# One stage for both attentions and the row phases between them

### What is the reference?

```
x = x + norm(attn0(norm(x)))   # 32 heads of 16, 8 key/value groups, rope, causal, dense + bias
x = x + norm(ffn0(norm(x)))    # router of 64, softmax, top 8: flat * w_sum + w_dense @ expert_bias
x = x + norm(attn1(norm(x)))   # the same shape, another rope, no bias
x = x + norm(moe1(norm(x)))    # 16 experts, top 4 by sigmoid gate, one shared expert, silu(g) * u
```

### What does the change do?

One function, `core_phase`, replaces the two attention stages and the two row phases behind them; `first_phase` keeps the row work ahead of the first attention. An attention is cut into query ranges of 4, 2 and 2 blocks. A set is one group of heads in one range; there are 48 of them. The row work of a range (a section) is laid into the sets of the following ranges, one slot after a score; the sixth section follows the last set. PSUM now holds 3 banks for maxima, 2 for exps, 1 for outputs and 2 for row work; up to the ninth and tenth set the latter two also serve maxima and exps. Queries lie in quarters of 256 tokens. The quotient by the denominator moves from the row phase to each set, the splits of weights into high and low parts from VectorE to GpSimd, and the normalised rows of the shared expert are read back and turned by the expert stage, like the rows of the other experts.

```diff
+QUERIES = [(0, 4), (4, 6), (6, 8)]
+PACKS = [[[(0, 0, 512, 0)], [(3, 384, 128, 0), (1, 128, 384, 128)], [(2, 256, 256, 0)]],
+         [[(kb, 0, 256, 0), (kb + 1, 0, 256, 256)] for kb in (0, 2)] + [[(5, 128, 128, 0), (4, 0, 256, 128)]],
+         [[(kb, 0, 256, 0), (kb + 1, 0, 256, 256)] for kb in (0, 2, 4)] + [[(7, 128, 128, 0), (6, 0, 256, 128)]]]
-P_BUFS = 6
-U_BUFS = 4
-E_BUFS = 3
+P_BUFS, U_BUFS, E_BUFS = 4, 3, 2
+VALUES_AT = ((3, 7, 11), (3, 6, 10), (3, 6, 10, 14))
+EARLY_U, EARLY_E = UNIT0[10], E_AT["score", SCORE0[9]]
+SECTIONS = [Plan((0, 9, 46, 55), FIRST_HOPS, range(0, 4)), Plan((0, 9), FIRST_HOPS, range(4, 6)),
+            Plan((0, 9), FIRST_HOPS, range(6, 8)), Plan((0, 7, 14, 21), LATER_HOPS, range(0, 4)),
+            Plan((0, 7), LATER_HOPS, range(4, 6)), Plan((0, 7), LATER_HOPS, range(6, 8))]
+SPAN = [(SCORE0[9] + 12, SCORE0[20] + 8), (SCORE0[20] + 10, SCORE0[27]), (SCORE0[27] + 2, SCORE0[35] + 8),
+        (SCORE0[35] + 10, SCORE0[41] + 8), (SCORE0[41] + 12, SCORE0[48] - 2)]
+LATER = {"PE": 1, "POOL": 0, "ACT": 1, "DVE": 0, "SP": 1}
+def slot_places():
+    places = [[] for _ in range(SCORE0[-1])]
+    for n, (start, end) in enumerate(SPAN):
+        free = [p for p in range(start, end) if p - SCORE0[set_of(p)] not in VALUES_AT[kind_of(set_of(p))]]
+        for slot in range(SECTIONS[n].slots):
+            places[free[slot * len(free) // SECTIONS[n].slots]].append((n, slot))
+    return places
...
         @block.tensor
+            def score(X, s):
...
+                for kb, q0, w, col in PACKS[c][n]:
+                    k_at, q1 = K_AT + kb * P, q0 + w
+                    while q0 < q1:
+                        to = min(q1, (q0 // QUART + 1) * QUART)
+                        q_at = q0 // QUART * REP * QUART + j * QUART + q0 % QUART
+                        last = nc.tensor.matmul(psE[E_BANK[E_AT["score", k]]][:, col:col + to - q0], stack[rows, slot, k_at:k_at + P],
+                                                stack[rows, slot, q_at:q_at + to - q0], start=True, stop=True)
+                        col, q0 = col + to - q0, to
...
+            for X in range(SETS):
+                c = kind_of(X)
+                for s in range(SCORE0[X + 1] - SCORE0[X]):
+                    p = SCORE0[X] + s
+                    score(X, s)
+                    half = len(PLACES[p + 1]) // 2
+                    ahead(PLACES[p + 1][:half])
+                    if s in VALUES_AT[c] and not (s == VALUES_AT[c][0] and X == 0):
+                        values(valued)
+                        valued += 1
+                    ahead(PLACES[p + 1][half:])
+                    for n, slot in SLOTS_AFTER[p - LATER["PE"]]:
+                        SECTIONS[n].step(slot, parts[n // KINDS])
+            values(valued)
+            for slot in range(SECTIONS[LAST].slots):
+                SECTIONS[LAST].step(slot, parts[1])
...
 def moe_phase(nc, name, const, moe, io, out):
...
+                if exist[0] and shared(v):
+                    if v >= 2:
+                        sp.wait_ge(s_xT, v - 1)
+                    for c in range(2):
+                        at = slice(v * WIDE + c * P, v * WIDE + (c + 1) * P)
+                        sp.dma_start(xg[par][:, c, :], io["rows"][at, :]).then_inc(s_xs[par], 16)
...
-            row_phase(nc, "a0_", const, attn, io, before=0)
-            attention_phase(nc, "b0_", 0, const, attn, io)
-            row_phase(nc, "c0_", const, attn, io, after=0, ffn=True, before=1)
-            attention_phase(nc, "b1_", 1, const, attn, io)
...
-        row_phase(nc, "c1_", const, None, io, after=1, moe=moe)
+            first_phase(nc, "a_", const, v_of, io)
+            core_phase(nc, const, v_of, io, moe)
         moe_phase(nc, "m_", const, moe, io, out)
```

More of the change, by code:

```diff
@@ L76, in apart @@
     engine.nop(nofuse=True)
-def one(ap_of_blocks, i):
-    return ap_of_blocks[:, bass.ds(i, 1), :].rearrange("p a w -> p (a w)")
 class Plan:
[L90 to L109, removed]
@@ L112, with __init__, at @@
-D_HOPS = ["d_divide", "d_high", "d_low", "d_project", "d_project2", "d_stats", "d_rstd", "d_apply", "d_add"]
-F_HOPS = ["f_rstd", "f_apply", "f_turn", "f_take", "f_logits", "f_max", "f_exp", "f_choose", "f_turn_w",
-          "f_mix", "f_sum", "g_rstd", "g_apply", "g_add"]
+    def __init__(self, starts, hops, blocks):
+        self.starts, self.hops, self.blocks = starts, hops, blocks
+        self.slots = starts[-1] + len(hops)
+    def at(self, slot):
+        for i, start in zip(self.blocks, self.starts):
+            if 0 <= slot - start < len(self.hops):
+                yield self.hops[slot - start], i
@@ new lines, in step, with order, adds, rstd_of @@
+    def step(self, slot, parts, oldest_first=True):
+        for hop, i in list(self.at(slot)) if oldest_first else list(self.at(slot))[::-1]:
+            if hop in parts:
+                parts[hop](i)
+    def order(self):
+        return [pair for slot in range(self.slots) for pair in self.at(slot)]
+def adds(m):
+    return 5 * (m // 3) + 2 * (m % 3)
+def rstd_of(pool, nc, n, i, neg_half):
+    pool.wait_ge(n["s_mv"], i + 1)
+    nc.gpsimd.tensor_scalar(n["rstd"][:, i, :], n["mv"][:, i, 1:2], EPS, 1.0, ALU.add, ALU.mult).then_inc(n["s_ve"], 1)
+    pool.wait_ge(n["s_ve"], i + 1)
+    nc.gpsimd.tensor_tensor(n["rstd"][:, i, :], n["rstd"][:, i, :], neg_half[:], ALU.pow).then_inc(n["s_rstd"], 1)
+    pool.wait_ge(n["s_rstd"], i + 1)
+    nc.gpsimd.tensor_scalar(n["shift"][:, i, :], n["mv"][:, i, 0:1], n["rstd"][:, i, :], -1.0, ALU.mult,
+                            ALU.mult).then_inc(n["s_shift"], 1)
@@ L115, with q_part @@
 A_HOPS = ["a_rstd", "a_apply", "a_turn", "a_high", "a_low", "p_q0a", "p_q0b", "p_q1a", "p_q1b", "p_ka", "p_kb", "p_va",
           "p_vb", "r_hi", "r_lo", "r_mid", "r_end"]
-M_HOPS = ["m_rstd", "m_apply", "m_turn", "m_take", "m_logits", "m_exp", "m_choose", "m_count", "m_slot", "m_scatter"]
-def row_phase(nc, name, const, attn, io, after=None, ffn=False, before=None, moe=None):
-    x, ident, identb, ones_row, neg_half = (const[k] for k in ("x", "ident", "identb", "ones_row", "neg_half"))
+def q_part(io, layer, part, quarter, u):
+    return io[f"q_parts{layer}"][part, quarter, u].rearrange("f p t -> p f t")
@@ L124, in row_phase, with k_part, first_phase @@
+def k_part(io, layer, part, quarter):
+    return io[f"k_parts{layer}"][part, :, quarter * QUART:(quarter + 1) * QUART]
+def first_phase(nc, name, const, v_of, io):
+    x, ident, neg_half = (const[k] for k in ("x", "ident", "neg_half"))
+    plan = Plan(range(0, 4 * NB, 4), ["first_stats"] + A_HOPS, range(NB))
     with ExitStack() as ctx:
@@ L126, in row_phase @@
         sem = b.sem
[L127 to L134, removed]
@@ L143, in row_phase @@
[L143 to L164, removed]
@@ L179, in row_phase @@
[L179 to L195, removed]
@@ L234, in row_phase @@
-        sums = []
-        plan.run({h: (lambda i, h=h: sums.append((h, i))) for h in ("d_add", "g_add")})
-        n_first = KC if after is not None else 0
-        split_slot = [-1] * n_first + [(3 + 4 * k if after is not None else k) for k in range(len(splits) - n_first)]
-        assert before is None or max(split_slot) + 1 < plan.slot("p_q0a", 1)
-        def sums_after(stage, i):
-            return sums.index((stage, i)) + 1
+        norm = norm_of(b, "a")
+        s_load = sem("s_load")
@@ new lines, in first_phase @@
+        s_x = [sem(f"s_x{i}") for i in range(NB)]
+        yt = b.sb("yt", [P, H])
+        w_raw = [b.sb(f"w_raw{n}", [P, WCOLS]) for n in range(2)]
+        s_w_raw = [sem(f"s_w_raw{n}") for n in range(2)]
+        wq_hi, wq_lo = b.sb("wq_hi", [P, KC, WCOLS], F32R), b.sb("wq_lo", [P, KC, WCOLS], F32R)
+        bqk, bv = b.sb("bqk", [P, CHUNKS - 1]), b.sb("bv", [P, P])
+        n_hi = [b.sb(f"n_hi{n}", [P, KC, QUART], F32R) for n in range(2)]
+        n_lo = [b.sb(f"n_lo{n}", [P, KC, QUART], F32R) for n in range(2)]
@@ new lines, in first_phase @@
+        tables = b.sb("tables", [P, S // QUART, 4, QUART])
+        t_cos, t_sin = ([b.sb(f"{k}{n}", [P, 2, QUART]) for n in range(2)] for k in ("t_cos", "t_sin"))
+        turned = [b.sb(f"turned{n}", [P, 2, QUART]) for n in range(3)]
+        pieces = [[b.sb(f"piece{part}{n}", [P, 2, QUART], BF16) for part in range(PARTS)] for n in range(3)]
+        psQ = [b.ps(f"psQ{n}", [P, 2, QUART]) for n in range(2)]
+        psV = b.ps("psV", [P, 2, P])
+        psT = b.ps("psT", [P, KC, P])
+        (s_w_hi, s_w_lo, s_nTp, s_n_hi, s_n_lo, s_qk, s_vp, s_rope, s_turned, s_high, s_rest, s_mid, s_low, s_v) = map(
+            sem, ("s_w_hi", "s_w_lo", "s_nTp", "s_n_hi", "s_n_lo", "s_qk", "s_vp", "s_rope", "s_turned", "s_high", "s_rest",
+                  "s_mid", "s_low", "s_v"))
@@ L247, in ropes, with width_of @@
+        s_keep = [sem(f"s_keep{n}") for n in range(3)]
+        loads = [(bqk[:], io["bqk"]), (bv[:], io["bv"])]
+        loads += [(tables[:, n], io["turn0"][n]) for n in range(S // QUART)]
         def ropes(m):
-            if before != 0:
```

(167 more changed lines are left out.)

1510 lines of the change are left out of this document (823 added, 687 removed).

### Where does the old version spend its time?

The page is one execution under the profiler, slowest core; times in us unless marked ns, Lnnn a source line. Parts: engine busy times, 40 slices in busy tenths (PEclk is TensorE's granted clock), DMA queues, the critical chain, the costliest instruction groups (busy, mean ns, idle before and its releaser), DMA issues. The chain is left out here.

```text
span 1286.4 us, 20612 instructions
## 1 busy us (share of the span) xinstructions
PE 997.1 (78%) x6918; PEld 668.3 (52%) x6918; DVE 803.0 (62%) x1740; ACT 628.9 (49%) x1218; POOL 391.5 (30%) x566
## 2 busy tenths in 40 slices
PE   0968999999716998499999996356199999998920
PEld 0863444444214578434444431245199888988920
DVE  2658888887024788398888850367326565665636
ACT  2320677777712444117777775233136665666611
POOL 2341222112203454302112221156311444544423
PEclk9985999999956799759999999677599999999965
DMA  5136122100062102551320001341145777777453
GB/s 190 46 94 108 37 44 56 29 14 10 12 208 64 34 13 62 113 91 22 59 47 10 12 10 27 107 88 32 58 148 185 251 226 230 255 244 251 158 211 133
DMA packets 82183, 128.34 MB, mean 100 GB/s; under 512 B 21483, under 2 KB 54251, under 8 KB 77108
## 3 DMA queue, kind: packets, MB, share of 16 engines
q1 hardware_dynamic: 72756, 105.22, 29.4%
q0 software_dynamic: 9344, 22.07, 5.3%
HBM read 101.52 MB, written 30.57 MB: 103 GB/s over the span
## 5 line engine op out<-in xcount | busy, mean ns | idle before, releaser
L1075 DVE TENSOR_REDUCE b_mraw<-b_psU 128x1 f32<-128x512 f32 (+3 forms) x768 | 368.0, 548 | 83.3 <-PE b_psU L1101 50.3
L1057 ACT ACTIVATE b_pt<-b_psE 128x512 f32<-128x512 f32 (+1 forms) x640 | 307.8, 566 | 127.5 <-PE b_psE L1114 124.6
L1098 PE MATMUL b_psU<-b_k,b_q 96*128 96x512 bf16 (+3 forms) x768 | 250.3, 358 | 45.2 <-DMA b_k<-k_parts_scratch 32.0
L1114 PE MATMUL b_psE<-b_q,b_k 99*128 99x512 bf16 (+3 forms) x768 | 220.2, 329 | 8.8 <-ACT b_pt L1057 3.4
L1004 POOL TENSOR_SCALAR_AFFINE_SELECT b_pt<-b_pt 128x512 f32<-128x512 f32 (+1 forms) x96 | 76.0, 792 | 353.9 <-DVE b_nm L1079 177.4
L1134 PE MATMUL b_psO<-b_pt,v 128*32 128x512 f32 (+3 forms) x1536 | 145.2, 495 | 1.4 <-POOL b_pt L1004 0.9
L1098 PEld LDWEIGHTS b_psU<-b_k,b_q 96*128 96x128 bf16 x768 | 76.6, 101 | 125.8 <-DVE b_mraw L1075 72.0
L1114 PEld LDWEIGHTS b_psE<-b_q,b_k 99*128 99x128 bf16 x768 | 70.2, 98 | 108.2 <-ACT b_pt L1057 61.6
L1549 PE MATMUL m_psG<-m_x_hi,m_gu_hi 128*128 128x256 f32 x416 | 120.6, 290 | 0.0
L1549 PE MATMUL m_psG<-m_x_hi,m_gu_lo 128*128 128x256 f32 x416 | 118.4, 285 | 0.0
L1549 PE MATMUL m_psG<-m_x_lo,m_gu_hi 128*128 128x256 f32 x416 | 118.3, 284 | 0.0
(11 more groups left out here) (261 smaller groups left out, 1873.9 us busy)
## 6 DMA issues: line engine op xcount, KB each, us to landing
m_raw_gu<-in_gu SPq DMA_DIRECT2D x27, 1024.0 KB, 4.9
m_raw_dn<-in_dn SPq DMA_DIRECT2D x27, 512.0 KB, 4.4
b_q<-q_parts_scratch SPq DMA_DIRECT2D x16, 384.0 KB, 7.3
b_q<-q_parts_scratch SPq DMA_DIRECT2D x16, 256.0 KB, 7.9
ctx_scratch<-b_ob SPq DMA_DIRECT2D x128, 32.0 KB
c_inv<-rden_scratch SPq DMA_DIRECT2D x64, 64.0 KB
c_ctx_raw<-ctx_scratch SPq DMA_DIRECT2D x16, 256.0 KB, 3.6
q_parts_scratch<-a_piece SPq DMA_DIRECT2D x24, 128.0 KB
```

Source lines behind the costliest of these rows:

```text
L1057: nc.scalar.activation(pt[x % P_BUFS][:, j, 0:width], psE[(REP * x + j) % E_BUFS][:, 0:width], ACT.Exp, scale=scale).then_inc(s_p, 1)
L1075: nc.vector.tensor_reduce(at, psU[u % U_BUFS][:, 0:nk], AX.X, ALU.max).then_inc(s_max, 1)
L1098: last = nc.tensor.matmul(out[:, 0:nk], q[0:STACK, g * REP + j, qb * P:(qb + 1) * P], k[0:STACK, g, k0:k0 + nk], start=True, stop=not diag ...
L1114: last = nc.tensor.matmul(psE[x % E_BUFS][:, col:col + w], k[rows, g, kb * P:(kb + 1) * P], q[rows, g * REP + j, q0:q0 + w], start=True, s ...
```

### What were the times without the change?

| | us |
|---|---|
| median of 3 runs | 1299.68 (1296.47 to 1302.01) |
| the profiled execution, its own time | 1288.83 |
| its span in the trace | 1286.4 |
| TensorE matmul busy (PE) | 997.1 |
| TensorE weight load busy (PEld, overlaps PE) | 668.3 |
| VectorE busy (DVE) | 803.0 |
| ScalarE busy (ACT) | 628.9 |
| GpSimd busy (POOL) | 391.5 |
| mean granted TensorE clock | 0.876 of full |

### What happened to the run time?

Change in run time: +4.1%.

| | before | after |
|---|---|---|
| median, us | 1298.08 (1296.37 to 1302.01, 4 runs) | 1351.55 (1349.57 to 1353.66, 4 runs) |
| ratio to before | | 1.0408, 95% interval 1.0377 to 1.0439 |
| span in the trace, us | 1286.4 | 1349.7 |
| TensorE / VectorE / ScalarE / GpSimd busy, us | 997.1 / 803.0 / 628.9 / 391.5 | 1046.1 / 802.2 / 657.1 / 451.5 |
| mean granted TensorE clock | 0.876 | 0.893 |

The change makes the kernel 4.1% slower. The profiled execution of the kernel before was some 9 us shorter than the median, so the spans of the two traces differ by 63.3 us where the medians differ by 53.5.

The account below looks back on a forecast made before the run. It took TensorE as already full in attention, with time lost around it. 165 us saved, less 35 for narrower products, 10 for tiles and 25 for banks and lockstep, gave net 95 us: 1205 us, range 1140 to 1265.

Parts of the forecast that it names:

- 60 us for it: Attention's added cost: 35 us for score products split into 256 columns, 25 us for fewer banks and lockstep.
- the old steady pace, 0.70 us each: Attention stages with TensorE full: 0.70 us for each of a layer's 320 scores, about 225 us per layer.
- 35 us for narrower products: Attention: 512 score products split into 256 columns, taken at 0.07 us each, 35 us added.
- 25 us for banks and lockstep: Attention: fewer score and maxima banks, rows and scores in lockstep on in-order queues, 25 us added as an estimate.
- 165 us off the path: Total saving: idle stretches some 60 us, attention starts and ends 35, middle row stage 45, last row stage 25.
- 95 us of matmuls of the middle row stage: Row stage between the attentions: its matmuls remain, about 95 us at full clock, while 45 us come off.
- 25 us off the last one: Last row stage: some 25 us saved, as only the last two blocks still follow the attention.
- The gaps between the stages: Idle stretches between stages come off the path, some 60 us.
- 10 were forecast for the four tiles: Expert stage: four shared tiles are now turned there, 10 us added.
- the losing side: Attention: woven hops and two exp banks hold queues in step, 0.95 us per score, 1340 us; slower by over 0.5%: 0.09.

### Why was the prediction wrong?

**The main cause.** The attention became slower by itself. Cut into 48 sets, and with all row work taken out of them, it takes 593.9 us from the first exp to the last, where the two attentions before took 439.7 us for the same 640 scores: 154 us more. The forecast had 60 us for it. Against that, laying row work among the sets and closing the gaps gained 90 us: everything else between the first exp and the experts fell from 362.4 us (223.2 between the attentions, 139.2 behind them) to 272.6 us (188.9 that row work adds among the sets, 83.7 behind them). The first exp also came 11 us earlier, and the experts lost 10. That is 154 - 90 - 11 + 10 = 63 us, as the spans of the two traces differ.

**The step that failed.** The sum let scores run on at the old steady pace, 0.70 us each, and added 35 us for narrower products and 25 us for banks and lockstep. That pace belonged to groups of 40 scores with 23 transfers each. A set of 12 or 16 scores has 17 to 20 of its own, and a quotient, which the sum does not name. The runs put 0.93 us in its place, with no row work in the sets: 43 us of the 154 go when the quotient is left out as well, 30 more when the attention gets back its two PSUM banks, and 81 us are left. The 35 us for narrower products are not among them as far as TensorE's busy time tells: its score products take 13.8 us for 40 scores, and took 13.9. In steady sets 40 scores take 32.2 us then and not 28.2, which makes 64 of the 81 us. Half of these 4.0 us are more value products and products for the maxima, half are waits of the value products, most of them for the causal mask or for the copy out of the one output bank. Neither was undone by itself, so what the 81 us are is read from the trace and not shown by a run.

**The largest piece that one undoing shows is the quotient.** With its transfers, reciprocal and multiplication left out of the changed kernel, the experts start 60.8 us earlier, 7.6 us before those in the trace of the old kernel. The forecast moved this quotient out of the row phases without a price; the times that it read are those of engines, and the multiplication is off TensorE. But the quotient means six transfers a set (one for the denominators, one for their inverses, four to spread these), and SyncE issues them one after another, among the 6 to 9 loads of a later set and the four stores of the outputs, at some 0.3 to 0.6 us each: in a set without row work 10.0 of 11.7 us. With the loads on ScalarE's queue the kernel took 1324.88 us in place of 1351.55; with the multiplication moved behind the causal mask, 1348.16. So taking the loads out of SyncE's queue is shown to be worth 27 us (20 to 36 between single runs), and the multiplication's place little or nothing. The quotient does not hold every set: 24 sets with row work among them take 413.6 us with it and 413.8 without it, and its price lies ahead of them and behind. How the rest of the 60.8 us divides between SyncE's other issues and the length of the chain (denominator out, inverse out and back, output out, transfers in series) was not separated. The Trainium skill, "DMA: Bandwidth & Descriptors", section "Issuing engines are not separate DMA queues", says that starting transfers on several engines saves only the time on the issuing sequencer, "which is usually small relative to the DMA itself". This case agrees that something is saved, 27 us, and shows the time not to be small here: an issue took mostly 0.3 to 0.6 us, the loads landed 1.8 to 2.7 us after it in the median, and the issues of a set filled 10.0 of 11.7 us.

**The row work was also sized too small.** The forecast took 165 us off the path, and 101 us came off (90 and 11). It kept 95 us of matmuls of the middle row stage, at full clock, and took 25 us off the last one. Among the sets row work adds 189 us, 164 of them as busy time of TensorE, and 25 us are idle. By an estimate 127 us of it belong to the middle stage (the 462nd exp starts 566.7 us after the first, and 439.5 us without row work) and 62 to the last one. As the time behind the attention shrank by 55.5 us only, the last stage gained nothing. The 95 us were an estimate at the full clock, and the clock granted in this stage was 0.92 in the mean. It was low behind stretches in which TensorE had stood idle: TensorE worked 0.81 of the 6 us from 238 to 244, and 1.92 of the 7 us from 753 to 760, and the clock was 0.83 from 240 to 280 and 0.59 from 760 to 800. From 440 to 480 us, where TensorE was busy 37.27 of 40, it stood at 1.00. How much of the 189 us the clock makes was not measured.

**What held.** The gaps between the stages did close, and the clock rose from 0.876 to 0.893 as a mean. The expert stage lost 10.1 us in the trace, and 10 were forecast for the four tiles; but with the same tiles it lost only 6.3 us with the multiplication moved and 3.2 us with the loads on ScalarE's queue, so that the match is in part luck. The gap ahead of the last row work did not shrink: TensorE stands idle 22.7 us there before the change and 22.4 us after it. Without the quotient it is 7.5 us, so most of it is the quotient's chain of transfers.

**The way it was seen.** The forecast did name the losing side, a score at 0.95 us, and gave 1340 us for it, near the 1351.55 measured. The mechanism named was hops (the steps of row work) and exp banks in step. The pace came out at 0.93 us with no hop in the sets at all, and the banks, those for maxima and those for exps, make 30 of the 154 us; with hops it is 1.22 us per score (782.8 / 640). That the number came so near is mostly luck.

### What carries over to other kernels?

A steady pace read from a trace belongs to the size of the unit of work that was traced. When a change cuts that unit in three, count what each unit does once, transfers above all, and set the issuing queue's time beside the new unit's length, as one does for the engines; here 17 to 20 issues of about half a microsecond met a set of 12 scores worth 8.5 us at the old pace, where a group of 40 had 23 in 28.2 us. A wait that stands out in a timeline may be a symptom: with the operation that waits moved, the wait fell from 18.0 to 3.6 us in the stretch looked at and the kernel took 1348.16 us in place of 1351.55; with the loads taken out of the queue ahead of it, 1324.88.

### What was not expected of the hardware?

Most plain transfers kept SyncE's queue for 0.3 to 0.6 us here, with little regard to what they move (the store of the inverses, 8 KB, 0.34 and 0.42; a load of 64 KB, 0.59; four broadcasts of 64 KB, 1.81 together; the first load of a set, 96 KB, stood out with 1.36 once and took 0.60 in the next set). In a set of 12 scores this queue was fuller than any engine, 10.0 of 11.7 us against TensorE's 8.85, and it stands in no busy row of the profile's page.
